# A three-stage decoder layer on eight cores: a few operations change engine, small casts change form, and the orders and banks are set anew

**Profile.** How to read it: one execution, slowest core, us unless ns; L and a number is a source line. 1 busy time by engine, 2 the same in 40 slices (tenths; PEclk the granted TensorE clock), 3 DMA queues, 4 the chain that set the end, 5 groups by cost and what they waited for, 6 DMA issues and landing times.

```text
span 136.6 us, 3393 instructions; the slowest of 8 cores (135.6 to 136.6 us)
## 1 busy us (share of the span) xinstructions
PE 119.8 (88%) x1290; PEld 86.3 (63%) x1290; DVE 116.6 (85%) x297; ACT 84.3 (62%) x162; POOL 68.8 (50%) x112
## 2 busy tenths in 40 slices
PE   5999999999756998998997797999899889697871
PEld 5978888845222483664486585774667769596650
DVE  5546997978789998986999995988889999999981
ACT  3348033064097608929943597793699879898652
POOL 7421699768000352084942979008952546180881
PEclk9999988889899999999999999999999999999998
DMA  3699784799920000000000000000000000000013
GB/s 102 169 269 256 195 115 85 200 365 270 293 79 0 5 0 2 5 0 0 7 0 0 0 7 0 5 0 0 0 5 0 0 5 0 2 2 5 0 38 115
DMA packets 11328, 8.88 MB, mean 65 GB/s; under 512 B 1328, under 2 KB 11056, under 8 KB 11312
## 3 DMA queue, kind: packets, MB, share of 16 engines
q1 hardware_dynamic: 11040, 8.54, 23.4%
q10 hardware_dynamic: 272, 0.13, 0.3%
HBM read 8.14 MB, written 0.52 MB: 63 GB/s over the span
## 4 chain that ended last, share of the span: by engine, by line
PE 42%; DVE 37%; ACT 7%; DMA 4%; issue 4%; SPq 2%; POOL 1%; POOLq 0%; DVEq 0%
PE bank L1487 19%; DVE stage L1200 12%; PE bank L1599 6%; DMA stage<-in_w_qkv 4%; ACT prob2T L785 3%; DVE tmax L1057 3%; PE bank L1666 3%; DVE amax L1214 3%; PE bank L1739 2%; PE bank L1630 2%; DVE xt_in L1085 2%; DVE bank L1130 2%; PE bank L1752 2%; PE bank L1642 2%; PE bank L1713 1%
## 5 line engine op out<-in xcount | busy, mean ns | idle before, releaser
L444 POOL TENSOR_TENSOR oT_l<-o,oT_h 128x512 f16<-128x512 f32 x7 | 8.1, 1158 | 21.0 <-ACT oT_h L676 20.9
L1200 DVE SCALAR_TENSOR_TENSOR stage<-bank,conv_sb,stage 128x127 f32<-128x127 f32 x64 | 17.5, 340 | 0.2 <-ACT stage L810 0.2
L810 ACT ACTIVATE stage<-bank,conv_sb 128x128 f32<-128x128 f32 x32 | 12.0, 464 | 1.7 <-PE bank L1487 1.7
L737 ACT ACTIVATE probT<-bank 128x512 f32<-128x512 f32 x16 | 8.6, 601 | 5.6 <-PE bank L1618 5.6
L511 POOL TENSOR_TENSOR ve<-mv,eps_ln 128x1 f32<-128x1 f32 x12 | 2.6, 220 | 18.3 <-DVE mv L1173 11.7
L1057 DVE TRANSPOSE_TENSOR_REDUCE tmax<-bank 128x16 f32<-128x512 f32 x16 | 10.0, 682 | 2.1 <-PE bank L1599 2.0
L785 ACT ACTIVATE prob2T<-bank 128x512 f32<-128x512 f32 x16 | 8.4, 610 | 5.0 <-PE bank L1739 5.0
L1487 PE MATMUL bank<-xt_h,w_h 128*128 128x256 f16 x36 | 10.4, 289 | 0.2 <-DVE w_l L997 0.2
L1138 DVE TRANSPOSE_TENSOR_REDUCE tmax<-bank 128x16 f32<-128x512 f32 x16 | 10.6, 688 | 0.0
L1487 PE MATMUL bank<-xt_l,w_h 128*128 128x256 f16 x36 | 10.4, 289 | 0.0
L1487 PE MATMUL bank<-xt_h,w_l 128*128 128x256 f16 x36 | 10.4, 289 | 0.0
(11 more groups left out here) (201 smaller groups left out, 352.6 us busy)
## 6 DMA issues: line engine op xcount, KB each, us to landing
stage<-in_w_t SPq DMA_DIRECT2D x2, 1024.0 KB, 10.6
stage<-in_w_qkv SPq DMA_DIRECT2D x8, 128.0 KB, 4.9
prob2T<-in_w_o SPq DMA_DIRECT2D x1, 1024.0 KB, 15.3
stage<-in_w_qkv SPq DMA_DIRECT2D x2, 256.0 KB, 4.8
ct_in<-in_ctx_t SPq DMA_DIRECT2D x2, 256.0 KB, 7.3
x_in<-in_x SPq DMA_DIRECT2D x1, 512.0 KB, 13.3
out<-x_in SPq DMA_DIRECT2D x4, 128.0 KB, 1.8
xt_in<-in_x_t SPq DMA_DIRECT2D x3, 128.0 KB, 5.0
```

Of the source, the lines that this page charges most:

```text
L737: act.activation(probT[:, b % 2, g, :, :].rearrange("p i s -> p (i s)"), bank[A_S[b][g]][:, :], ACT.Exp).then_inc(a_exp, 1)
L810: last = act.activation(y[c][:, k].rearrange("p r s -> p (r s)"), bank[C_UP[c][i]][:, m * n:(m + 1) * n], ACT.Identity, scale=conv_sb[:, k ...
L1200: last = dve.scalar_tensor_tensor(y[c][:, k, :, dst], src[:, m, :, frm], conv_sb[:, k, tap:tap + 1], y[c][:, k, :, dst], ALU.mult, ALU.add)
```

**Starting point.**

- median of 3 runs: 137.27 us (137.21 to 137.43)
- the profiled execution's own time: 138.37 us
- its span, slowest core: 136.6 us (cores 135.6 to 136.6)
- granted TensorE clock, mean of a core: 0.973 to 0.980
- VectorE (DVE) busy: 116.6 us, 85%
- TensorE (PE) busy: 119.8 us, 88%
- ScalarE (ACT) busy: 84.3 us, 62%
- GpSimd (POOL) busy: 68.8 us, 50%
- the chain that ended last: PE 42%, DVE 37%, ACT 7%, DMA 4%

**Reference program.**

```python
# 1. self attention, 16 query heads on 4 key heads of 64, rotary positions
q, k, v = x @ Wq, x @ Wk, x @ Wv
q = q * cos + rotate_half(q) * sin;  k = k * cos + rotate_half(k) * sin
x = layernorm(x + softmax(q @ k.T / 8) @ v @ Wo + bo)
# 2. cross attention over ctx, 16 heads of 16, additive mask of -1e9
x = layernorm(x + softmax(q2 @ k2.T / 4 + mask * -1e9) @ v2 @ Wo2.T + bo2)
# 3. quantised feed-forward, 1024 hidden
aq = lambda x: clip(round(x * 127 / amax(x)), -128, 127) * amax(x) / 127   # per token
wq = lambda w: clip(round(w / mean(abs(w))), -1, 1) * mean(abs(w))
h = silu(depthwise_conv1d_of_3(aq(x) @ wq(w1).T))
x = layernorm(x + aq(h) @ wq(w2).T)
```

**Change tried.** Four things. Five operations leave VectorE for GpSimd (two rotations, the blocks of self-attention batch 0, the low part (1, 0), the hidden rounding (3, 0)), and two token roundings go the other way. Two small casts of VectorE are written as a max over one element. Some waits of TensorE are stated in another order (`late`). The orders of all four compute engines and the tables of banks are set anew.

```diff
-ROT_VECTOR, ROT_POOL = ((3, 1), (4, 1)), ((0, 0), (1, 1), (0, 1), (1, 0), (2, 1), (2, 0), (5, 0), (5, 1), (3, 0), (4, 0))
+ROT_VECTOR, ROT_POOL = (), ((0, 1), (0, 0), (1, 1), (1, 0), (2, 0), (2, 1), (4, 1), (3, 0), (4, 0), (5, 1), (5, 0), (3, 1))
-A_BLOCKS_VECTOR, A_BLOCKS_POOL = (0, 1, 2), (3,)
+A_BLOCKS_VECTOR, A_BLOCKS_POOL = (1, 2), (0, 3)
-LOW_VECTOR, LOW_POOL = ((1, 0),), ((0, 0), (0, 1), (1, 1), (2, 0), (2, 1), (3, 0), (3, 1))
+LOW_VECTOR, LOW_POOL = (), ((0, 0), (0, 1), (1, 0), (1, 1), (2, 0), (2, 1), (3, 0), (3, 1))
-XR_VECTOR, XR_POOL = (), (0, 1, 2, 3)
-ROUND_VECTOR, ROUND_POOL = ((3, 0),), ((0, 0), (0, 1), (1, 0), (1, 1), (2, 0), (2, 1), (3, 1))
+XR_VECTOR, XR_POOL = (0, 1), (2, 3)
+ROUND_VECTOR, ROUND_POOL = (), ((0, 0), (0, 1), (1, 0), (1, 1), (2, 0), (2, 1), (3, 0), (3, 1))
...
-A_S = ((6, 5, 1, 2), (4, 7, 3, 0), (5, 2, 7, 3), (5, 6, 0, 1))
+A_S = ((6, 1, 4, 2), (3, 7, 5, 0), (5, 3, 7, 2), (6, 5, 0, 1))
...
-C_UP = ((0, 4), (0, 3), (5, 0), (4, 6))
+C_UP = ((0, 4), (6, 1), (4, 3), (7, 5))
...
 # GpSimd
+            a_xbias(0)
+            a_own_blocks(0)
+            a_rotate(5, 0)
+            a_xbias(1)
+            a_rotate(3, 1)
             a_out_low(0, 0)
             a_out_low(0, 1)
...
+            c_round_h(3, 0)
             c_round_h(3, 1)
...
 # VectorE, in a_negative (and the like for rinv_h in a_inverse)
-                dve.tensor_copy(nmax_h[:, b % 2, :], nmax[:, b % 2, :]).then_inc(a_nmax, 1)
+                dve.tensor_reduce(nmax_h[:, b % 2, :], nmax[:, b % 2, :].rearrange("p (n e) -> p n e", e=1), AX.X,
+                                  ALU.max).then_inc(a_nmax, 1)
...
             a_divide(1, 1)
             a_layernorm(0)
-            a_out_low(1, 0)
             a_col_max(3, 0)
...
+            c_left_tap(3, 1)
             c_hidden_max(2, 0)
-            c_right_tap(3, 0)
-            c_left_tap(3, 1)
+            c_right_tap(3, 1)
             c_hidden_first(2)
             c_hidden_max(2, 1)
-            c_right_tap(3, 1)
             c_hidden_clip(2)
             c_hidden_scale(2)
             c_hidden_max(3, 0)
-            c_residual(0)
             c_hidden_first(3)
             c_hidden_max(3, 1)
             c_hidden_clip(3)
             c_hidden_scale(3)
-            c_round_h(3, 0)
+            c_residual(0)
             c_stats(0)
...
 # TensorE
+            def take_late(late):
+
+                if late:
+                    pe.wait_ge(*late)
...
-            def a_scores(b, *free):
+            def a_scores(b, *free, late=None):
+
+                take_late(late)
...
-            a_scores(2, (a_spr, 1))
+            a_scores(2, late=(a_spr, 1))
...
-            fill(0, 3, (b_q, 4))
-            b_mask_scores(3, (b_nmax, 3))
+            b_mask_scores(3, (b_q, 4), late=(b_nmax, 3))
```

More of the change, by code:

```diff
@@ L82 @@
[L82 to L86, removed]
+MASK_T = 7
+A_S = ((6, 1, 4, 2), (3, 7, 5, 0), (5, 3, 7, 2), (6, 5, 0, 1))
+A_MAXT = (3, 6, 1, 3)
+A_W = ((1, 6), (0, 4), (2, 5), (7, 5))
+A_SUM = (2, 6, 7, 1)
+A_SPR = ((3, 4), (1, 6), (3, 4), (1, 2))
+A_WO = (4, 2, 1, 4)
+A_X1T = (3, 2, 0, 7)
+B_K = (3, 3)
+B_V = (0, 5)
+B_Q = (4, 7, 6, 7)
+B_S = ((4, 3, 0, 6), (5, 2, 7, 1), (0, 4, 6, 3), (2, 1, 5, 7))
@@ L89, in count @@
+B_MAXT = (2, 3, 2, 6)
+B_W = (0, 2, 6, 0)
+B_RT = (5, 2, 3, 2)
+B_OT = (5, 2, 3, 0)
+B_WO = (1, 5, 3, 3)
+C_X = (0, 6, 6, 7)
+C_UP = ((0, 4), (6, 1), (4, 3), (7, 5))
+C_TH = ((7, 0), (3, 0), (2, 1), (1, 3))
+C_TQ = ((6, 7), (3, 2), (3, 1), (4, 5))
+C_DOWN = (6, 5, 0, 7)
+W_TOTAL = 1
+FILL = (3, 5, 5, 5, 6, 6, 3, 4, 1, 6)
 def count(per_batch, b, j):
@@ L593, in _ @@
             spread_tables()
+            b_context_high(0)
+            a_rotate(0, 1)
+            b_context_high(1)
+            b_context_low(0)
             a_rotate(0, 0)
-            b_context_high(0)
-            b_context_low(0)
+            b_context_low(1)
             a_rotate(1, 1)
-            b_context_high(1)
-            a_rotate(0, 1)
-            b_context_low(1)
             a_rotate(1, 0)
+            a_rotate(2, 0)
             a_rotate(2, 1)
[L603 to L606, removed]
+            a_rotate(4, 1)
             a_rotate(3, 0)
             a_rotate(4, 0)
+            a_rotate(5, 1)
+            head_picks()
+            a_xbias(0)
[3 more added lines that the diff above has]
+            a_rotate(3, 1)
             a_out_low(0, 0)
             a_out_low(0, 1)
-            a_xbias(0)
+            a_xbias(2)
+            a_xbias(3)
             a_rsd(0)
+            a_out_low(1, 0)
             a_out_low(1, 1)
             a_own_blocks(3)
+            a_rsd(1)
+            a_layernorm(1)
+            a_out_low(2, 0)
+            a_out_low(2, 1)
             x1_bias(0)
[L616 to L621, removed]
             a_out_low(3, 0)
-            a_rsd(2)
             mask_idents()
             a_out_low(3, 1)
-            a_xbias(3)
+            a_rsd(2)
             x1_bias(1)
+            a_rsd(3)
+            a_layernorm(3)
             mask_rest()
@@ L870, in _ @@
             b_keys(1, 1)
+            copy_mask()
+            out_weights_high()
             a_exps(0, 0)
@@ L957, in _ @@
             c_centre(3, 0)
+            c_centre(3, 1)
+            c_quantised(0, 0)
             c_silu(2, 0)
-            c_quantised(0, 0)
-            c_centre(3, 1)
             c_silu(2, 1)
@@ L1088, in a_inverse @@
                     dve.wait_ge(k_pick, 3)
-                dve.tensor_copy(rinv_h[:, b % 2, :], rinvT[:, b % 2, :]).then_inc(a_inv, 1)
+                dve.tensor_reduce(rinv_h[:, b % 2, :], rinvT[:, b % 2, :].rearrange("p (n e) -> p n e", e=1), AX.X,
+                                  ALU.max).then_inc(a_inv, 1)
                 dve.wait_ge(a_inv, 3 * b + 2)
@@ L1094, in a_divide @@
             def a_divide(b, p):
+                dve.wait_ge(a_spr, count(2, b, p))
                 dve.wait_ge(a_weighed, count(2, b, p))
-                dve.wait_ge(a_spr, count(2, b, p))
                 dve.tensor_tensor(o[:, b % 2, 4 * p * S:4 * (p + 1) * S], bank[A_W[b][p]][:, :],
@@ L1404, in _ @@
             b_col_max(3, 3)
+            c_round_x(1)
             b_negative(3)
@@ L1844, in _ @@
             a_project_q(2, 1, (a_prod, 3))
-            a_project_v(0)
-            a_project_v(1)
+            a_project_v(0, (a_prod, 4))
             a_project_q(3, 0, (a_prod, 7))
-            a_project_q(3, 1, (a_v, 1))
+            a_project_q(3, 1)
+            a_project_v(1, (a_prod, 9))
+            b_project_k(0)
             b_project_v(0)
-            turn_mask((a_prod, 13))
-            b_project_k(0)
-            a_scores(0, (a_prod, 16), (a_v, 2))
-            b_project_k(1, (b_v, 1))
-            b_project_v(1, (b_k, 2))
-            a_turn_max(0)
-            a_scores(1, (a_nmax, 1), (b_k, 4))
+            a_scores(0, (a_prod, 15), (a_v, 2))
+            b_project_k(1, (b_k, 2))
+            b_project_v(1, (a_prod, 18))
+            turn_mask()
+            a_turn_max(0, (b_k, 4))
+            a_scores(1, (a_nmax, 1), (m_copied, 1))
             a_shift(0)
@@ L1881, in _ @@
             a_spread_inverse(2, (b_q, 1))
-            a_weigh(2, 0)
-            a_weigh(2, 1, (a_exp, 13))
+            a_weigh(2, 0, (a_res, 2))
+            a_weigh(2, 1, (a_exp, 14))
             a_sums(3)
-            b_scores(0, (a_spr, 6), (a_res, 2))
-            a_weigh(3, 0, (a_o, 6))
+            b_scores(0, (a_spr, 6))
+            a_weigh(3, 0)
             a_spread_inverse(3)
@@ L1933, in _ @@
             c_turn_h(0, 0)
+            fill(0, 3, (b_res, 3))
             b_turn_out(3)
+            b_project_out(3)
+            c_transpose_in(2, (c_right, 3))
             c_turn_h(0, 1)
-            b_project_out(3)
-            c_transpose_in(2)
-            c_turn_h(1, 0, (c_sact, 1))
+            c_turn_h(1, 0, (b_res, 4))
             fill(1, 3)
             c_project_up(2, 0)
-            c_project_up(2, 1)
-            fill(2, 3, (c_sact, 2))
+            c_project_up(2, 1, (c_sact, 3))
+            c_turn_h(1, 1)
+            fill(2, 3)
             fill(3, 3)
-            c_turn_h(1, 1, (c_sact, 3))
             fill(4, 3)
@@ L1947, in _ @@
             c_project_up(3, 0)
-            c_turn_h(2, 0)
+            fill(5, 3)
             c_project_up(3, 1)
             c_turn_q(0, 0)
-            fill(5, 3)
             fill(6, 3)
-            c_project_down(0, 0)
-            c_turn_h(2, 1)
-            c_turn_q(0, 1)
-            fill(7, 3)
-            c_turn_q(1, 0, (c_sact, 6))
-            c_turn_h(3, 0)
-            c_turn_q(1, 1)
+            c_turn_h(2, 0)
+            c_turn_h(2, 1)
+            c_turn_q(0, 1, (c_right, 7))
+            fill(7, 3)
+            c_turn_q(1, 0)
+            c_turn_q(1, 1, (c_sact, 5))
+            c_project_down(0, 0)
+            c_turn_h(3, 0, (c_sact, 6))
             c_project_down(0, 1)
-            c_turn_h(3, 1)
+            c_turn_h(3, 1, (c_hq, 3))
+            c_turn_q(2, 0, (c_sact, 8))
             c_project_down(1, 0)
```

(3 more changed lines are left out.)

154 lines of the change are left out of this document (66 added, 88 removed).

**Outcome.** Faster: a run takes 0.7% less time than it did.

| | before | after |
|---|---|---|
| median, same chip | 137.34 us (20 runs) | 136.77 us (20 runs) |
| ratio, 95% interval | | 0.993 [0.9909, 0.9952], about 0.96 us |
| profiled execution, its own time | 138.37 us | 135.65 us |
| its cores | 135.6 to 136.6 us | 133.3 to 133.9 us |
| granted TensorE clock | 0.973 to 0.980 | 0.995 to 1.000 |

The prediction (136.4 us, 135.2 to 137.9) holds the time, the direction and nearly the size.

What follows compares the result with a forecast made beforehand. Bounds: TensorE in the first third, a TensorE-VectorE round trip around the attention batches, VectorE alone from about 100 us. Terms -0.4 - 0.1 + 0.2 + 0.3 - 0.6 - 0.3 = -0.9 us gave 136.4 us, range 135.2 to 137.9.

Steps and rivals of the forecast that it cites:

- VectorE is relieved of 2 us, of which 0.4 us counts: Whole kernel: operations leaving VectorE, less two token roundings gained, net some 2 us; mostly where it waits for TensorE: -0.4 us.
- The casts as a max: 0.1 us: VectorE's two small casts, written as a max of like length, were to save 0.1 us in all.
- The blocks of batch 0 on GpSimd: +0.2 us: Path to the first exponentials: shift blocks take 1.15 us on GpSimd instead of 0.42, counted as plus 0.2 us.
- The two last roundings one behind the other: +0.3 us: Tail: last hidden rounding runs behind its twin on GpSimd, 0.73 us each, instead of beside it: plus 0.3 us.
- The tail's right tap ahead of a hidden maximum: -0.6 us: Tail, VectorE: last right tap goes ahead of a 0.67 us maximum and a residual leaves the gap: minus 0.6 us.
- The forecast's own rival: GpSimd arrives last at first shift and last roundings (0.7 us each), tail gain vanishes: 138.3 us; slower given 0.29.
- Waits on the instruction, banks and other orders: -0.3 us: Many short gaps: waits sitting on the instruction, new banks and remaining orders together were to save 0.3 us.

**Why the total was right and most of its terms were not.**

The kernel became 0.96 us faster (ratio 0.993 [0.9909, 0.9952]); the forecast was 0.9 us. Two causes carry it: a shorter front, the larger one in the median of the eight cores, and 0.55 us behind it, the larger one in the slowest core, which sets the time.

The first is one the forecast priced in the wrong place: **the front of the kernel, worth about 1.0 us in the median core.** Between its first product for the rotary keys and its first column maximum VectorE works without a gap but for one wait, in 16.17 us on every core before (at full clock). After, it takes 15.11 us at best and 15.40 in the middle: the rotation of keys is gone (0.44 us from start to start), a wait of 1.02 us for GpSimd to free the `qT` buffer is gone, and VectorE's split of the cross weights is 0.40 us longer (1.61 us instead of 1.21). Neither the rotation nor GpSimd's order pays alone. With only the rotation moved, the stretch took 16.11 us and the kernel 137.38 against 137.51 us (0.999 [0.9971, 1.001]). With only GpSimd's first ten calls moved (rotations and context splits) the stretch took 15.95 us in the middle and the ratio was 0.9994 [0.9966, 1.0022]. With these ten calls put back in the new kernel the stretch took 16.35 us on every core (the wait of 1.02 us stayed away, but the splits grew by 0.42 and 0.77 us), the median core was 0.55 us shorter than that of the kernel before, and the ratio was 0.9954 [0.992, 0.9988]; with them in, the median core was 1.5 us shorter (133.15 against 134.65 and 134.72 us in two kernels that are otherwise nearly the new one). Whether these two moves would do without VectorE's and TensorE's own new orders in the front wasn't measured: those were never put back alone.

The second cause is **0.55 us behind the second negated maximum** (93.42 to 92.87 us, on every core within 0.04), from the orders and banks of attention and feed-forward and the operations that changed engine there; the parts weren't told apart. It is all that is left with GpSimd's ten calls put back (0.55 us in the median core), and so more than half of the 0.96 us: in the slowest core the front adds only about 0.3 us (0.993 against 0.9954), which those two intervals don't separate.

Those 1.5 us are the median core's. The time is the slowest core's, and there a third to a half is **given back by scatter**: the slowest core is 0.45 to 0.65 us above the median core before, and 0.95 to 1.15 after. Two things can make it. First, GpSimd now meets VectorE's splits at a moment set by the arrival of the context load, so the fixed 1.02 us became 0.40 to 1.31 us, core by core. Second, calls that need a late load now stand in front of calls that everybody waits for: GpSimd's first context split (3.4 to 5.0 us of waiting), ScalarE's key biases (5.8 us in one late core), its cast of the output weights (1.8 us in another). The runs speak most clearly for GpSimd's order: with its ten calls put back and both ScalarE calls left in front of their loads, the slowest core was 0.5 us above the median core, and none of 64 core spans was over 1 us above it, as against 11 of 136 in the new kernel. With the two ScalarE calls moved behind and GpSimd's new order kept, it was 0.75 us, 1 core of 40, and a ratio of 0.987 [0.9821, 0.9921]. So the ScalarE calls seem to matter once the front is short, but the interval overlaps that of the change: their share is not shown.

Point by point:

- **VectorE is relieved of 2 us, of which 0.4 us counts.** The number fits (the key rotation is worth 0.44 us of start-to-start time), but only with the new orders beside it: alone it gave 0.06 us of the stretch, as VectorE then waited 0.29 us for the scores. Of the rest the other rotation gave nothing (VectorE's wait for the next scores grew from 0.49 to 1.56 us), nor did the low part (1, 0): the stretch around it, from the third to the fourth negated maximum, stayed at 7.94 us. Two prices were off: the key rotation took 0.52 us and not 0.68, and the two token roundings 0.33 us each and not 0.4.
- **The casts as a max: 0.1 us.** One form is shorter (244 to 186 ns), the other isn't (282 to 286), and with both and the stated waits put back, the stretch behind the second negated maximum took 92.84 us against 92.87. Measured: 0.
- **The blocks of batch 0 on GpSimd: +0.2 us.** Measured: 0. They took 1148 ns instead of 424, but from the first negated maximum to the first exponentials it is 2.59 us in both kernels, and to the second negated maximum 5.53 and 5.54 us. So these blocks are not what the exponentials wait for.
- **The two last roundings one behind the other: +0.3 us.** The lead over the kernel before falls from 2.73 us at the last scale to 2.32 at the end of the last rounding, so the 0.4 us are there, but most comes back in the norms: from the last scale to the end the tail is 0.07 us longer. Measured: +0.07.
- **The tail's right tap ahead of a hidden maximum: -0.6 us.** The term that failed most. The tap itself gains 0.4 us on its surroundings (a lead of 3.13 us against 2.73) and has lost it at the next maximum, as VectorE works through its list without a gap there and the order inside the list didn't matter. All of the feed-forward tail up to the last scale gained 0.09 us. Measured: at most -0.09. The forecast's own rival had this half right ("VectorE's sum of work there is the limit").
- **Waits on the instruction, banks and other orders: -0.3 us.** The waits gave nothing, but what is left, orders and banks (with the moved operations there), gave 0.36 us in cross attention and 0.18 us in the stretches around it: 0.5 us, more than forecast.
- **GpSimd's new order in the front.** No term at all. The forecast priced the operations that changed engine and not the calls that only changed place, though the trace of before had the row: a wait of 1.02 us of VectorE ahead of its third products for `qT`, put down to GpSimd on five cores and to TensorE, then at 0.81 of its clock, on the other three, the slowest core among them. The scatter had no term either.

So the gains of 0.1 and 0.6 were empty or nearly so, the costs of 0.2 and 0.3 as well, and a front that had no term, most of it lost again in the slowest core to a scatter that had none either, made up for the difference: that the total agrees is largely luck. The profiled execution of before also misled. It held at least 14 us of TensorE at 0.81 of its clock, and there VectorE waited for the first scores (0.64 to 1.44 us) as it doesn't at full clock, so TensorE looked like the limit of the first third where VectorE and GpSimd were.

**What to carry to other kernels.**

Where an engine works without a gap, price a change by what it takes out of that stretch: its own calls, its waits for a buffer and the time its calls stretch to beside another engine's, and not by the order within it. A move of work between VectorE and GpSimd and a new order of GpSimd's calls were worth little apart here; try them together. When independent cores run side by side and the slowest sets the time, read the slowest core as well as the median one. Try calls that need a load in flight behind the calls that don't, however small they are; here that went with the best ratio, though its share is not settled.

**What the runs showed of the hardware.**

- **One execution at 0.81 of TensorE's clock on all cores.** From about 15 to between 29 and 31 us the granted clock was 0.81, neither of the two usual levels; 92 matmuls ran in 12 us there, against 101 with gaps at full clock. The Trainium skill, page "TensorE: Matmul & The Clock Gate", section "Seeing it yourself", tells of a peak-current limit at 13/16 of the clock once three or more cores of a die run dense matmuls. The value agrees (0.8125); but the profiled executions of the other kernels, with TensorE busy 87% of the span in the new one, had a median core at 0.998 to 1.000 on either die, so this limit didn't bind in them.
- **The clock's record can miss the lower level.** With four warming products fewer, TensorE was busy from 8 to 10 us on seven cores; six of them did only 12 to 14 matmuls where the seventh did 21, and the record showed 0.57 for one of the six and 1.00 for the other five. The Trainium skill, in the same section, calls these records unreliable on trn2, and the trace agrees: the count of matmuls is the safer reading.
- **GpSimd's handicap depends on the operation.** Against VectorE on the same shapes it took 693 to 486 ns for a scaling with rounding (1.4 times), 1398 to 682 for a product of two tensors in fp32 (2.0) and 1148 to 424 in bf16 (2.7). The 1398 is a mean with waits for VectorE in it; undisturbed it was 1270. The Trainium skill, page "GPSIMD Engine Reference", section "4.1 Engine selection", has one-input operations at about line rate and two-input ones about twice slower; the trace agrees for fp32 (1.9 undisturbed, 2.0 in the mean), is worse for bf16, and puts the one-input case at 1.4.
- **VectorE and GpSimd stop each other by whole operations.** VectorE's split of the cross weights took 1.21 us when it began first, and then GpSimd's operation beside it was longer (2.17 us instead of 1.16 for the same split of the context, in the kernel before); when GpSimd was under way, it was VectorE's that took 1.61 to 2.21 us. The Trainium skill, page "SBUF — State Buffer", section "SBUF: two separate sides", has the two engines share one pair of ports that whoever starts first keeps for its whole instruction, for VectorE operations with two inputs from SBUF among others. The traces agree: GpSimd's 2.17 us operation began at 20.19 us, VectorE's ran from 20.13 to 21.34, and the 1.01 us by which the former was longer is nearly the 1.15 us that the latter had left.
- **A small call can cost a whole load.** In one core of one profiled execution ScalarE stood 5.8 us in front of a bias call of 0.3 us, until its load had landed; the copy behind it, which on other cores ran at about 24 us, started at 27.64, and the first scores waited 1.79 us for it. Waits of up to 4.3 us at the same call on other cores cost at most 0.2 us, as the copy still came in time.
